# q, k and v in blocks of 128 channels, with the column lengths of a head summed over blocks and inverted in two groups

## The chip, the cores and the metric

The kernel runs on one core of one Trainium2 chip. The metric is the device time of one launch, in microseconds (us). A core has TensorE (PE, matrix products), VectorE (DVE), ScalarE (ACT), GpSimd (POOL) and SyncE (SP, which here only issues DMAs), with 128 partitions of on-chip memory. They run their own instruction streams and meet through semaphores.

## The reference

Four images of 192 channels and 64x64 pixels pass two layers. Layer 0 is a state-space scan, which the change leaves alone. Layer 1 is attention over the pixels, in 4 heads of 48 channels:

```python
qkv = einsum('bchw,oc->bohw', groupnorm(x), w_qkv) + b_qkv      # 576 channels
qkv = depthwise_conv_3x3(qkv, w_dw) + b_dw                      # each channel by itself, padding 1
q, k, v = split(qkv, 3, axis=1)                                 # 192 channels each
q, k = q / max(norm(q), 1e-12), k / max(norm(k), 1e-12)         # norm over the 48 channels of a head, per pixel
out = softmax(temperature * q^T k) v                            # per head, 4096 x 4096
x = x + einsum('bchw,oc->bohw', out, w_proj) + b_proj
```

## The kernel before

Each image passes four stages: `layer0_project`, `scan_and_attend`, `layer0_finish` and `layer1_project`. The attention of an image is done beside the stages of the next one, and for the last image in a stage of its own. It is cut into steps of 128 keys by 1024 queries: TensorE makes scores (L722), ScalarE takes their exponential (L756), TensorE multiplies with v (L737). In `layer1_project` (tiles named `l1pre`) of images 2 to 4 there are 64 such steps of the image before. Image 1 has none. A barrier ends each stage.

`layer1_project` is what the change touches. Its 576 channels are 6 blocks `j` of 96 (q in 0 and 1, k in 2 and 3, v in 4 and 5), a block on 96 partitions with its 4096 pixels. For a block:

- TensorE projects 8 chunks of 512 pixels (`project`, L1476), ScalarE moves them with a bias into a padded image `pad[j % 2]` (L1558).
- VectorE filters (`convolve`): 9 taps on each half image, 18 instructions of 2048 elements (L1664, L1667). For image 1 three of the nine taps come from TensorE instead (`first_taps`, L1493, with diagonal weights), which ScalarE moves to `qkv` (L1570), so that 12 instructions are left; block 0 always has 18.
- For q and k, ScalarE squares (L1588), TensorE sums over the channels of a head with a matrix of ones (L1505, four strips of 32 columns), ScalarE takes the root (L1592) and stores the lengths (L1596). SyncE loads them in another layout (L1406), VectorE clips and inverts (L1692, L1696, `invert`), SyncE stores the inverses (L1414) and loads them spread over a head's rows into `inv_b` (L1420). VectorE multiplies and splits the result into two half-precision parts `hi` and `lo` (`normalize`, L1702 to L1713), which SyncE stores (L1430).
- v is turned by TensorE (`turn_v`, L1518), moved by ScalarE to `vt` (L1615) and stored (L1622).

What sets the order is `plan()`, which TensorE and ScalarE both follow: for block `j`, first the lengths of block `j - 2`, then the projection of `j` with 5 attention steps between its chunks, the taps of TensorE if there are any, and 11 steps more (16 in all for each of the blocks 1 to 4). VectorE goes by blocks: `convolve(j)`, in whose second half `invert(j - 1)` stands, then `normalize(j - 1)`.

At the end the stage of images 2 to 4 also finishes the image before in 8 pieces: SyncE loads the attention's sums, the residual and the inverted denominators (`load_piece`, L1387 to L1394, four pieces ahead), VectorE multiplies (`scale`, L1687), TensorE projects (`finish`, L1528 and L1530, two tiles a piece), ScalarE moves the tile (L1630), SyncE stores it (L1444). The multiplications stand between the taps of block 5. Before the last piece is in, images 2 and 3 also load the next image, 3 MB (L1437).

## Time and profile before

| | |
|---|---|
| median of 3 runs | 7092.93 us (7088.94 to 7104.48) |
| the profiled execution | 7096.89 us, of which the span is 7095.1 us |
| PE, DVE, ACT, POOL busy | 78%, 73%, 57%, 26% |
| `layer1_project`, images 1 to 4 | 284.9, 373.4, 367.6, 353.1 us, 1379 us together |

The last row is read from the windows between the first instruction of the stage and that of the next stage. The whole page has shares over all stages. Timelines list instructions of one line that follow each other as one row: start and length in us, engine, line, instruction, tiles written and read, shape, count, and in brackets how long the engine stood idle before it and what released it.

### The profile page before, as it was taken

How to read it: one execution, taken by the hardware profiler on the slowest of the kernel's cores; microseconds unless marked ns; L12 is line 12 of the kernel's file. 1: busy time of each engine (PE TensorE's matmuls, PEld its weight loads, DVE VectorE, ACT ScalarE, POOL GpSimd, SP SyncE). 2: the span in 40 equal slices, each digit the busy share in tenths (PEclk: the TensorE clock that was granted, in tenths of full speed). 3: DMA queues.
4: the chain of work that ended last, by engine and by line, in shares of the span. 5: the costliest groups of instructions: out<-in, count | busy, mean ns of one | idle time of the engine just before them, and what ended most of it. 6: DMA issues, size and time to landing. Idle time of an engine off the chain costs nothing. (4 is left out here: it accounts for less than half of the span.)

```text
span 7095.1 us, 89154 instructions
## 1 busy us (share of the span) xinstructions
PE 5547.1 (78%) x35324; PEld 2253.2 (32%) x35324; DVE 5185.6 (73%) x3664; ACT 4049.6 (57%) x3964; POOL 1838.1 (26%) x838
## 2 busy tenths in 40 slices
PE   6322215867999988767999898768999898699997
PEld 2000002222333333222333333223333333235664
DVE  5899988877999887857999878867999879700001
ACT  3422211336888744436888645346888645277774
POOL 0365640002555500002655400003555400000000
PEclk8555557877999998877999999878999999799998
DMA  3433330235333232534434222524334321611223
GB/s 98 166 102 111 110 124 21 59 110 187 122 117 122 73 118 52 125 111 168 132 111 132 93 85 58 137 108 166 121 121 130 130 55 43 143 32 29 39 35 79
DMA packets 223334, 722.43 MB, mean 102 GB/s; under 512 B 43948, under 2 KB 51576, under 8 KB 201304
## 3 DMA queue, kind: packets, MB, share of 16 engines
q1 hardware_dynamic: 208464, 660.42, 31.2%
q10 hardware_dynamic: 14440, 56.20, 2.5%
q8 instruction: 280, 4.59, 0.3%
q14 instruction: 150, 1.23, 0.1%
HBM read 507.29 MB, written 209.19 MB: 101 GB/s over the span
## 5 line engine op out<-in xcount | busy, mean ns | idle before, releaser
L756 ACT ACTIVATE mix_p<-mix_ps_s,keep_temp 128x1024 f32<-128x1024 f32 x1664 | 1999.0, 1202 | 568.3 <-PE mix_ps_s L722 314.0
L1072 DVE TENSOR_TENSOR_SCAN mix_h<-mix_da,mix_carry,mix_ps_dbu 128x1024 f32<-128x1024 f32 x768 | 1802.0, 2346 | 115.6 <-ACT mix_da L1008 38.6
L1039 POOL TENSOR_TENSOR mix_hc<-mix_h,mix_bc 128x1024 f32<-128x1024 f32 x576 | 1360.4, 2362 | 942.1 <-DVE mix_ps_dbu L1056 936.4
L737 PE MATMUL mix_ps_o<-mix_p,mix_v 128*64 128x512 f32 x4608 | 1187.6, 594 | 12.5 <-ACT mix_o L780 12.5
L1008 ACT ACTIVATE mix_da<-image_or_replicas,keep_a 128x1024 f32<-128x1024 f32 x768 | 874.3, 1140 | 509.4 <-DVE mix_h L1072 509.3
L1039 POOL TENSOR_TENSOR mix_hc<-mix_h,batch_bc 128x1024 f32<-128x1024 f32 x192 | 453.1, 2360 | 2242.6 <-DVE mix_ps_dbu L1056 2208.9
L983 PE MATMUL mix_ps_y<-mix_hc,keep_sel 128*32 128x512 f32 x3072 | 465.1, 716 | 592.8 <-POOL mix_hc L1039 592.8
L1667 DVE SCALAR_TENSOR_TENSOR l1pre_qkv<-l1pre_pad,keep_dw,l1pre_qkv 96x2048 f32<-96x2048 f32 x354 | 812.2, 2339 | 3.5
L1056 DVE TENSOR_TENSOR mix_ps_dbu<-image_or_replicas,mix_bc 128x1024 f32<-128x1024 f32 x576 | 710.6, 1234 | 63.8 <-DVE mix_h L1072 5.0
L839 PE MATMUL mix_ps_o<-mix_p,mix_v 64*64 64x512 f32 x4096 | 691.2, 595 | 7.1 <-issue 7.1
L825 PE MATMUL mix_ps_s<-mix_q,mix_k 64*64 64x512 f16 x6144 | 636.2, 380 | 56.4 <-DMA mix_v<-scratch_v 44.1
L848 DVE COPY mix_o<-mix_ps_o 113x512 f32<-113x512 f32 x16 | 11.1, 692 | 834.8 <-PE mix_ps_o L839 834.8
L1259 DVE SCALAR_TENSOR_TENSOR l0post_acc<-l0post_pad,keep_le,l0post_acc 128x1024 f32<-128x1024 f32 (+1 forms) x448 | 476.8, 1125 | 2.3
L722 PE MATMUL mix_ps_s<-batch_q,batch_k 96*64 96x512 f16 x3072 | 405.9, 386 | 72.7 <-PEq L66 58.9
L418 PE MATMUL l0pre_ps_ps<-image_or_replicas,l0pre_in_proj 96*128 96x512 f32 x768 | 386.8, 667 | 94.6 <-ACT l0pre_z_silu L486 66.6
L1476 PE MATMUL l1pre_ps_ps<-image_or_replicas,l1pre_w_qkv 96*96 96x512 f32 x768 | 397.7, 673 | 25.4 <-DVE image_or_replicas L1642 25.4
L722 PE MATMUL mix_ps_s<-mix_q,batch_k 96*64 96x512 f16 x3072 | 396.8, 379 | 0.0
L737 PEld LDWEIGHTS mix_ps_o<-mix_p,mix_v 128*64 128x64 f32 x4608 | 322.7, 138 | 232.0 <-ACT mix_p L756 30.0
L983 PEld LDWEIGHTS mix_ps_y<-mix_hc,keep_sel 128*32 128x32 f32 x3072 | 79.2, 117 | 962.3 <-POOL mix_hc L1039 801.6
L825 PEld LDWEIGHTS mix_ps_s<-mix_q,mix_k 64*64 64x64 f16 x6144 | 293.5, 108 | 285.3 <-issue 87.1
L756 ACT ACTIVATE l0post_p<-l0post_ps_s,keep_temp 128x1024 f32<-128x1024 f32 x192 | 231.2, 1205 | 200.8 <-PE l0post_ps_s L722 200.7
L722 PEld LDWEIGHTS mix_ps_s<-batch_q,batch_k 96*64 96x64 f16 x3072 | 171.0, 111 | 404.1 <-issue 281.1
(186 smaller groups left out, 6042.3 us busy)
## 6 DMA issues: line engine op xcount, KB each, us to landing
image_or_replicas<-scratch_delta SPq DMA_DIRECT2D x192, 512.0 KB, 6.1
image_or_replicas<-scratch_du SPq DMA_DIRECT2D x192, 512.0 KB, 7.0
mix_bc<-scratch_bc SPq DMA_DIRECT2D x96, 512.0 KB, 5.7
scratch_u<-l0pre_u_conv SPq DMA_DIRECT2D x12, 2048.0 KB, 6.6
scratch_z<-l0pre_z_silu ACTq DMA_DIRECT2D x48, 512.0 KB, 3.8
mix_u<-scratch_u SPq DMA_DIRECT2D x192, 128.0 KB, 3.0
scratch_y<-mix_y SPq DMA_DIRECT2D x192, 128.0 KB, 2.4
l0post_y_in<-scratch_y SPq DMA_DIRECT2D x24, 1024.0 KB, 6.4
```

Source lines behind the costliest of these rows:

```text
L722: mm = pe.matmul(self.s_ps[keys * 64:(keys + 1) * 64, g % self.s_bufs, cols], self.k[kv][:, t * 128 + keys * 64:t * 128 + (keys + 1) * 64] ...
L737: mm = pe.matmul(self.o_ps[half * VROW:(half + 1) * VROW, i % self.o_bufs, :], self.v[:, kv, t, :], self.p[:, g % 3, half * BANK:(half + 1 ...
L756: act.activation(self.p[:, g % 3, :], self.s_ps[:, g % self.s_bufs, :], ACT.Exp, bias=self.keep["temp"][:, 1, h:h + 1], scale=self.keep["t ...
L825: mm = pe.matmul(self.s_ps[keys * 64:(keys + 1) * 64, g % self.s_bufs, half * BANK:(half + 1) * BANK], self.k[half * 64:(half + 1) * 64, k ...
L839: mm = pe.matmul(self.o_ps[half * VROW:(half + 1) * VROW, i % self.o_bufs, keys, :], self.v[keys * 64:(keys + 1) * 64, kv, t, :], self.p[k ...
L983: mm = pe.matmul(y_ps[strip:strip + GC, :], keep["sel"][:, :], hc[:, (2 * k + e) % RC, half * BANK:(half + 1) * BANK], start=(q == 0), sto ...
L1008: act.activation(da[:, s % RD, :], rep[:, i % 2, e, 0, :], ACT.Exp, scale=keep["a"][:, col:col + 1]).then_inc(da_ready, 1)
L1039: pool.tensor_tensor(hc[:, s % RC, :], h[:, s % RH, :], bc[q][:, 1, :], ALU.mult).then_inc(hc_ready, 1)
L1056: dve.tensor_tensor(dbu[:, :], rep[:, i % 2, e, 1, :], bc[q][:, 0, :], ALU.mult).then_inc(dbu_ready, 1)
L1072: dve.tensor_tensor_scan(h[:, s % RH, :], da[:, s % RD, :], dbu[:, :], carry[:, col:col + 1], ALU.mult, ALU.add).then_inc(h_ready, 1)
L1259: ins = dve.scalar_tensor_tensor(dst, src, w, dst, ALU.mult, ALU.add)
L1667: ins = dve.scalar_tensor_tensor(dst, src, w, dst, ALU.mult, ALU.add)
```

## The change

Blocks have 128 channels: block 0 is channels 0 to 127 of q, block 1 the other 64 of q with 64 of k, block 2 the other 128 of k, block 3 the first 128 of v, and block 4 the last 64 of v with its upper half image on partitions 0 to 63 and its lower half on 64 to 127. So block 4 has 4 chunks, 9 taps (6 for image 1), and an edge row copied between the halves. A head can now lie in two blocks. Its squares are summed in one PSUM bank over both, and all lengths of heads 0 to 4 (blocks 0 and 1) are inverted together in `convolve(2)`, those of heads 5 to 7 in `convolve(3)`. `normalize(0)` follows `convolve(2)`, and `normalize(1)` and `normalize(2)` follow `convolve(3)`. There are three buffers `qkv` for five blocks, and `vt` uses `inv_b` and `qkv[2]`. The 64 attention steps are dealt out by `UNTIL`. All eight `scale` stand behind the last tap. Tables are loaded in rows for the new blocks in `setup`.

```diff
+NBK = 5
+ROW_RUNS = [(0, 0, 96), (0, 96, 32), ...                       # 11 runs of rows
+HEAD_RUNS = [(h, c // 128, c % 128, ...                        # (head, block, row, rows), 10 runs
@@ setup
-            (keep["head_sum"][:, 0:2], io["head_sum"]),
-            (keep["dw"][:, :, :], io["dw"]),
+                for j, r, n in ROW_RUNS:
+                    p = first_channel(j, r) % CB
+                    sp.dma_start(dw[r:r + n, j, :], io["dw"][p:p + n, :, :].rearrange("p k j -> p (k j)")).then_inc(loaded, 16)
...
+                    sp.wait_ge(cleared, 1)
+                    for h, j, r, n in HEAD_RUNS:
+                        sp.dma_start(keep["head_sum"][r:r + n, j, 24 + h:25 + h], io["head_sum"][0:n, 0:1]).then_inc(heads, 16)
+                sp.wait_ge(heads, 16 * len(HEAD_RUNS))
@@ layer1_project
-        BEHIND = (att.steps - (NB - 2) * BESIDE) // (NB - 2)
+        UNTIL = [att.steps * n // 64 for n in (0, 17, 36, 51, 64)]
...
-                beside = BESIDE if 1 <= j < NB - 1 else 0
+                beside = BESIDE if 1 <= j < V1 else 0
...
-                yield "attend", range(g, g + behind)
+                yield "attend", range(g, UNTIL[j])
@@ SyncE
+                for i in range(2):
+                    cols = slice(0, counts[i] * KT)
+                    sp.wait_ge(len_stored, 16 * (firsts[i] + counts[i]))
+                    sp.dma_start(length[:, cols], heads_flat("len", i)).then_inc(len_in, 16)
+                    sp.wait_ge(inv_ready, i + 1)
+                    sp.dma_start(heads_flat("inv", i), length[:, cols]).then_inc(inv_stored, 16)
+                    sp.wait_ge(inv_stored, 16 * (i + 1))
+                    load_inverse(i)
+                    store_parts(i)
+                load_inverse(2)
...
+                store_parts(2)
+                if units:
+                    sp.wait_ge(den_inv, 1)
...
+                    for i in range(FIN):
+                        load_piece(sp, i)
@@ TensorE, lengths
-                        for s in range(4):
-                            mm = pe.matmul(ss_ps[s * 32:(s + 1) * 32, :], keep["head_sum"][:, :],
-                                           sq[:, s // 2, s % 2 * BANK:(s % 2 + 1) * BANK], start=True, stop=True)
+                        for i in range(4):
+                            for of in ((0,), (0, 1), (1,))[j]:
+                                strip = of * 64 + half * 32
+                                mm = pe.matmul(ss_ps[strip:strip + 32, :], keep["head_sum"][:, j, 24 - 8 * i:56 - 8 * i],
+                                               sq[:, i // 2, i % 2 * BANK:(i % 2 + 1) * BANK],
+                                               start=(j == of and i == 0), stop=(j == of + 1 and i == 3))
@@ ScalarE, taps of TensorE and values
-                    if j >= QB:
-                        act.wait_ge(lo_ready, 2 * (j - QB + 1))
+                    if j >= 3:
+                        act.wait_ge(lo_ready, 2 * (j - 2))
...
+                    if j == V0 and g == 0:
+                        act.wait_ge(vt_ones, 2)
@@ VectorE
-                        if half == 1 and k == (5 if taps_of(j) else 3) and 1 <= j <= NQK:
-                            invert(j - 1)
+                        if half == 1 and k == (6 if taps_of(j) else 4) and j in (2, 3):
+                            invert(j - 2)
+                        if k == 3 and j == V1 and units:
                             dve.wait_ge(den_in, 16)
                             dve.reciprocal(den[:, :], den[:, :]).then_inc(den_inv, 1)
-                        if j == NB - 1 and k % 2 == 1:
-                            scale(half * 4 + k // 2)
...
+                for j in range(NBK):
                     convolve(j)
-                    if 1 <= j <= NQK:
-                        normalize(j - 1)
+                    if j == 2:
...
+                        normalize(0)
+                    if j == 3:
+                        normalize(1)
+                        normalize(2)
+                for i in range(PIECES):
+                    scale(i)
```

How it moves the instructions, for images 2 to 4. On VectorE, from the filter of block 1 to that of block 2, before:

```order
L1664 TENSOR_SCALAR l1pre_qkv<-l1pre_pad,keep_dw 96x2048 x2
L1667 SCALAR_TENSOR_TENSOR l1pre_qkv<-l1pre_pad,keep_dw,l1pre_qkv 96x2048 x6
L1692 TENSOR_SCALAR l1pre_length<-l1pre_length 128x64
L1696 RECIPROCAL l1pre_inv<-l1pre_length 128x64
L1667 SCALAR_TENSOR_TENSOR l1pre_qkv<-l1pre_pad,keep_dw,l1pre_qkv 96x2048 x10
L1702 TENSOR_TENSOR l1pre_qkv<-l1pre_qkv,l1pre_inv_b 96x2048 x2
L1708 CAST l1pre_hi<-l1pre_qkv 96x2048 x2
L1713 TENSOR_TENSOR l1pre_lo<-l1pre_qkv,l1pre_hi 96x2048 x2
```

and now, from block 1 through block 2:

```order
L1733 TENSOR_SCALAR l1pre_qkv<-l1pre_pad,keep_dw 128x2048 x2
L1736 SCALAR_TENSOR_TENSOR l1pre_qkv<-l1pre_pad,keep_dw,l1pre_qkv 128x2048 x16
L1733 TENSOR_SCALAR l1pre_qkv<-l1pre_pad,keep_dw 128x2048 x2
L1736 SCALAR_TENSOR_TENSOR l1pre_qkv<-l1pre_pad,keep_dw,l1pre_qkv 128x2048 x8
L1756 TENSOR_SCALAR l1pre_len_rows<-l1pre_len_rows 128x160
L1758 RECIPROCAL l1pre_len_rows<-l1pre_len_rows 128x160
L1736 SCALAR_TENSOR_TENSOR l1pre_qkv<-l1pre_pad,keep_dw,l1pre_qkv 128x2048 x8
L1781 MEMSET l1pre_pad 64x66
L1764 TENSOR_TENSOR l1pre_qkv<-l1pre_qkv,l1pre_inv_b 128x2048 x2
L1770 CAST l1pre_hi<-l1pre_qkv 128x2048 x2
L1775 TENSOR_TENSOR l1pre_lo<-l1pre_qkv,l1pre_hi 128x2048 x2
```

The inversion stood behind 8 taps of block 1 and needed block 0 alone. It now stands behind 28 taps, 10 of them of block 2, and needs the lengths of block 1 too. On ScalarE, behind the fifth attention step of the projection of block 2, before:

```order
L756 ACTIVATE l1pre_p<-l1pre_ps_s,keep_temp 128x1024 x12
L1588 ACTIVATE l1pre_sq<-l1pre_qkv 96x1024 x2
L1592 ACTIVATE l1pre_len_rows<-l1pre_ps_ss 128x512
L1596 DMA scratch_len<-l1pre_len_rows 4x512 x2
L1588 ACTIVATE l1pre_sq<-l1pre_qkv 96x1024 x2
L1592 ACTIVATE l1pre_len_rows<-l1pre_ps_ss 128x512
L1596 DMA scratch_len<-l1pre_len_rows 4x512 x2
```

and now:

```order
L770 ACTIVATE l1pre_p<-l1pre_ps_s,keep_temp 128x1024 x13
L794 ACTIVATE l1pre_o<-l1pre_ps_o 113x512
...
L770 ACTIVATE l1pre_p<-l1pre_ps_s,keep_temp 128x1024 x2
L1639 ACTIVATE l1pre_sq<-l1pre_qkv 128x1024 x4
L1646 ACTIVATE l1pre_len_rows<-l1pre_ps_ss 64x512
L1650 DMA scratch_len<-l1pre_len_rows 8x512 x5
```

Three more exponentials (the fifth step's own is in both counts) and the attention's store stand ahead of the squares of block 1. Their roots and stores, once for each half image, are now once for both blocks. On VectorE at the stage's end, before:

```order
L1664 TENSOR_SCALAR l1pre_qkv<-l1pre_pad,keep_dw 96x2048
L1667 SCALAR_TENSOR_TENSOR l1pre_qkv<-l1pre_pad,keep_dw,l1pre_qkv 96x2048
L1687 TENSOR_TENSOR l1pre_p<-l1pre_p 96x1024
L1667 SCALAR_TENSOR_TENSOR l1pre_qkv<-l1pre_pad,keep_dw,l1pre_qkv 96x2048 x2
L1687 TENSOR_TENSOR l1pre_v<-l1pre_v 96x1024
```

and now:

```order
L1733 TENSOR_SCALAR l1pre_qkv<-l1pre_pad,keep_dw 128x2048
L1736 SCALAR_TENSOR_TENSOR l1pre_qkv<-l1pre_pad,keep_dw,l1pre_qkv 128x2048 x3
L1745 RECIPROCAL l1pre_len_rows<-l1pre_len_rows 128x128
L1736 SCALAR_TENSOR_TENSOR l1pre_qkv<-l1pre_pad,keep_dw,l1pre_qkv 128x2048 x5
L1750 TENSOR_TENSOR l1pre_p<-l1pre_p 96x1024
L1750 TENSOR_TENSOR l1pre_v<-l1pre_v 96x1024
```

The inversion of the denominators moved from block 4 into the last block, and the pieces' multiplications from between the taps to behind them.

## Rows read from the trace of the kernel before

**Rows 1.** Windows: length, busy us per engine, clock, DMA share, GB/s.
```profile
1193.70:1478.60 284.90, 226.40 (x562) 84.28 (x562) 230.83 (x124) 89.43 (x130) 14.98 (x24) 0.83 0.29 73
2681.80:3055.20 373.40, 284.16 (x1186) 105.55 (x1186) 298.79 (x161) 161.35 (x180) 1.71 (x6) 0.84 0.40 98
5832.50:6185.60 353.10, 281.76 (x1186) 105.02 (x1186) 298.87 (x161) 161.37 (x180) 1.71 (x6) 0.85 0.38 95
```

**Rows 2.** Timeline of VectorE, second image: start, us, line, shape, [idle before].
```profile
2702.25 1.34 DVE L1664 TENSOR_SCALAR l1pre_qkv<-l1pre_pad,keep_dw 96x2048 f32<-96x2048 f32 x1 [11.99 <-ACT l1pre_pad L1558]
...
2742.91 2.60 DVE L1664 TENSOR_SCALAR l1pre_qkv<-l1pre_pad,keep_dw 96x2048 f32<-96x2048 f32 x2
...
2762.39 0.20 DVE L1692 TENSOR_SCALAR l1pre_length<-l1pre_length 128x64 f32<-128x64 f32 x1 [3.32 <-DMA l1pre_length<-scratch_len]
...
2762.62 0.55 DVE L1696 RECIPROCAL l1pre_inv<-l1pre_length 128x64 f32<-128x64 f32 x1
...
2785.63 4.48 DVE L1702 TENSOR_TENSOR l1pre_qkv<-l1pre_qkv,l1pre_inv_b 96x2048 f32<-96x2048 f32 x2
...
2796.82 2.60 DVE L1664 TENSOR_SCALAR l1pre_qkv<-l1pre_pad,keep_dw 96x2048 f32<-96x2048 f32 x2
```

**Rows 3.** Timeline of ScalarE, second image.
```profile
2746.73 1.21 ACT L756 ACTIVATE l1pre_p<-l1pre_ps_s,keep_temp 128x1024 f32<-128x1024 f32 x1 [0.52 <-PE l1pre_ps_s L722]
...
2747.84 1.99 ACT L1588 ACTIVATE l1pre_sq<-l1pre_qkv 96x1024 f32<-96x1024 f32 x2
...
2758.30 1.00 ACTq L1596 DMA_DIRECT2D scratch_len<-l1pre_len_rows  x2
...
2783.45 1.20 ACT L756 ACTIVATE l1pre_p<-l1pre_ps_s,keep_temp 128x1024 f32<-128x1024 f32 x1 [0.30 <-PE l1pre_ps_s L722]
```

**Rows 4.** Timeline of TensorE, second image.
```profile
2755.67 1.94 PE L1505 MATMUL l1pre_ps_ss<-l1pre_sq,keep_head_sum 96*32 96x512 f32 x8 [3.86 <-ACT l1pre_sq L1588]
...
2757.54 6.52 PE L1476 MATMUL l1pre_ps_ps<-image_or_replicas,l1pre_w_qkv 96*96 96x512 f32 x8
...
2805.58 1.06 PE L1505 MATMUL l1pre_ps_ss<-l1pre_sq,keep_head_sum 96*32 96x512 f32 x8 [2.33 <-ACT l1pre_sq L1588]
```

**Rows 5.** Timeline of SyncE's DMA issues, second image.
```profile
2760.49 0.35 SPq L1406 DMA_DIRECT2D l1pre_length<-scratch_len  x1
```

**Rows 6.** DMA issues: tile, queue, count, size, median us to landing.
```profile
l1pre_inv_b<-scratch_inv SPq DMA_DIRECT2D x32, 768.0 KB, 9.1
```

**Rows 7.** VectorE's timeline at the stage's end, second image.
```profile
2950.44 0.94 DVE L1678 RECIPROCAL l1pre_len_rows<-l1pre_len_rows 128x128 f32<-128x128 f32 x1
...
3055.36 0.69 DVE L255 BATCH_NORM_STATS2 l0pre_chunk_stats<-image_or_replicas 96x6 f32<-96x512 f32 x1 [33.35 <-issue]
```

**Rows 8.** SyncE's timeline at the stage's end.
```profile
2953.09 0.34 SPq L1387 DMA_DIRECT2D l1pre_p<-scratch_o  x1
```

**Rows 9.** Window of ten microseconds at the stage's end.
```profile
2970.00:2980.00 10.00, 8.16 (x12) 2.86 (x12) 6.40 (x4) 0.68 (x1) 0.00 (x0) 0.58 1.00 261
```

**Rows 10.** ScalarE's timeline at the stage's end.
```profile
3030.86 1.26 ACT L1630 ACTIVATE l1pre_sq<-l1pre_ps_ps,keep_chan 96x512 f32<-96x512 f32 x2 [15.94 <-DMA out<-l1pre_sq]
...
3039.41 0.68 ACT L1630 ACTIVATE l1pre_sq<-l1pre_ps_ps,keep_chan 96x512 f32<-96x512 f32 x1 [1.89 <-PE l1pre_ps_ps L1530]
```

**Rows 11.** ScalarE's timeline, first image.
```profile
1254.70 2.00 ACT L1588 ACTIVATE l1pre_sq<-l1pre_qkv 96x1024 f32<-96x1024 f32 x2 [1.32 <-DVE l1pre_qkv L1667]
...
1302.88 0.68 ACT L1570 ACTIVATE l1pre_qkv<-l1pre_ps_f,keep_dw 96x512 f32<-96x512 f32 x1 [1.89 <-PE l1pre_ps_f L1493]
```

**Rows 12.** TensorE's timeline, first image.
```profile
1282.08 20.76 PE L1493 MATMUL l1pre_ps_f<-l1pre_pad,l1pre_diag 96*96 96x512 f32 x48
```

**Rows 13.** VectorE's timeline, first image's end.
```profile
1455.60 11.88 DVE L1667 SCALAR_TENSOR_TENSOR l1pre_qkv<-l1pre_pad,keep_dw,l1pre_qkv 96x2048 f32<-96x2048 f32 x5
...
1478.59 0.69 DVE L255 BATCH_NORM_STATS2 l0pre_chunk_stats<-image_or_replicas 96x6 f32<-96x512 f32 x1 [11.11 <-PEq L66]
```

**Rows 14.** SyncE's timeline, setup.
```profile
9.74 10.56 SPq L139 DMA_DIRECT2D keep_a<-in_a_log  x16
```

More of the change, by code:

```diff
@@ L1328, in layer1_project @@
         b_qkv, b_dw, b_proj = keep["dw"][:, 9, :], keep["dw"][:, 10, :], keep["chan"][:, 2, :]
-        HALF = L // 2
+        head_runs = [[run for run in HEAD_RUNS if run[1] == j] for j in range(NQK)]
+        rows_in = [sum(len(runs) for runs in head_runs[:j + 1]) for j in range(NQK)]
+        part_runs = [[("q", 0, 0, 128)], [("q", 128, 0, 64), ("k", 0, 64, 64)], [("k", 64, 0, 128)]]
+        parts = [2 * sum(len(runs) for runs in part_runs[:j + 1]) for j in range(NQK)]
         PIECES = NCH if units else 0
@@ L1343, in layer1_project @@
                      [piece(v_flat, 0), piece(v_flat, 1), piece(w_flat, 0)],
-                     [piece(inv_b, i) for i in range(3)],
-                     [piece(pad_flat, i) for i in range(3)]]
+                     [piece(pad_flat, i) for i in range(3)],
+                     [piece(qkv[0:CB, 0, :], i) for i in range(3)]]
             fin_o, fin_r, fin_x1 = ([views[i][k].rearrange("p (k l) -> p k l", k=NCB) for i in range(FIN)] for k in range(3))
@@ L1363, in plan @@
             g = 0
-            for j in range(NB):
-                beside = BESIDE if 1 <= j < NB - 1 else 0
-                behind = (att.steps - g - beside if j == NB - 2 else BEHIND) if 1 <= j < NB - 1 else 0
+            for j in range(NBK):
+                beside = BESIDE if 1 <= j < V1 else 0
                 if j >= 2:
@@ L1381, in load_piece @@
             if i == 2:
-                sp.wait_ge(unit, 2 * NQK)
+                sp.wait_ge(conv, V0 + 1)
             if i == 3:
-                sp.wait_ge(conv, NB - 1)
+                sp.wait_ge(tile_done, tail_tile["turn", V0, KT // 4 - 1] + 1)
             if i >= FIN:
@@ L1402, in _, with load_inverse @@
                     att.load(sp, i)
[L1403 to L1415 removed]
+                def load_inverse(j):
@@ L1470, in project @@
                         pe.wait_ge(x_norm, NCB)
-                    for c in range(NCH):
+                    n = chunks_of(j)
+                    for c in range(n):
                         t = j * NCH + c
@@ L1475, in project @@
                         for k in range(NCB):
-                            mm = pe.matmul(ps[0:CB, t % 2, :], w_qkv[:, k, j * CB:(j + 1) * CB],
-                                           x[:, k, c * BANK:(c + 1) * BANK], start=(k == 0), stop=(k == NCB - 1))
+                            if j < V1:
+                                mm = pe.matmul(ps[:, t % 2, :], w_qkv[:, k, j * 128:(j + 1) * 128],
+                                               x[:, k, c * BANK:(c + 1) * BANK], start=(k == 0), stop=(k == NCB - 1))
+                            else:
+                                for half in range(2):
+                                    col = half * HALF + c * BANK
+                                    mm = pe.matmul(ps[half * 64:(half + 1) * 64, t % 2, :], w_qkv[:, k, j * 128:j * 128 + 64],
+                                                   x[:, k, col:col + BANK], start=(k == 0), stop=(k == NCB - 1))
                         mm.then_inc(tile_done, 1)
-                        for s in share(c, NCH, len(steps)):
+                        for s in share(c, n, len(steps)):
                             att.tensor(pe, steps[s])
@@ L1646, in convolve @@
                 def convolve(j):
[L1650 removed]
+                    order = [(k, half) for half in range(1 if j == V1 else 2) for k in range(9) if k not in taps_of(j)]
                     last = {}
[L1652 removed]
+                    if j >= 3:
+                        dve.wait_ge(lo_ready, 2 * (j - 2))
+                    for k, half in order if j == 0 else sorted(order):
                         n = H // 2
                         r0 = half * n
[L1655 removed]
+                        dst = qkv[:, slot[j], r0 * W:(r0 + n) * W].rearrange("p (r w) -> p r w", w=W)
                         src = pad[:, j % 2, r0 + k // 3:r0 + k // 3 + n, k % 3:k % 3 + W]
```

265 lines of the change are left out of this document (140 added, 125 removed).

## The prediction, made before the changed kernel ran

> **What bounds the kernel now.** I read the windows first: the four `layer1_project` stages are 1379 us, with VectorE busy 0.80 to 0.85 of each and TensorE about 0.8 [rows 1]. Then VectorE's timeline, since the change takes work from it. In images 2 to 4 it waits in each block for the lengths, 3.3 us in the block shown [rows 2]. So it is nearly the bound but not quite: the chain of TensorE and ScalarE, which do the attention steps, the squares and the projection in one fixed order, closes each cycle. Then the stage's end: VectorE's last tap is long done when the next stage starts, it was idle for 33 us before it [rows 7], ScalarE waited 16 us for a store, and the DMA engines were full [rows 9, 10]. So three things bound the stage in turn: VectorE with the attention chain until the last block, then the DMAs and TensorE's finishing tiles. The reader is to see that less work for VectorE shortens only the first.
>
> **VectorE's work.** Shapes go from 96 to 128 partitions at the same elements; the row of the trace nearest by shape is the 96-partition one and I take the same durations. Both ends: nothing dearer, or in proportion to partitions (a third more, which would undo the change; nothing speaks for it, since on this engine the time follows the 2048 elements). A block by 18 taps is 42.7 us from start to multiplication, less the wait of 3.3 and the inversion of 0.7: 38.7 [rows 2]. Block 0 takes 40.7, so nine taps on one half alone 20.3. A normalisation takes 11.2 [rows 2]. Gone are one block, half a block and one normalisation: 38.7 + 20.3 + 11.2 = 70 us for each of images 2 to 4. For image 1 (12 taps a block, six alone 14.2 by [rows 13]) about 53.
>
> **What takes the place of it, images 2 to 4.** I lay the new order out on the clock of image 2's stage, which begins at 2681.8.
>
> Attention chain. A step takes 1.21 + 0.52 = 1.73 us [rows 3]. 17 steps instead of 16 precede the squares of block 0, which start at 2747.8 + 1.7 = 2749.6. Before, squares of a half took 2.0 us and the four sums ran side by side, 1.06 us at 2.4 GHz [rows 3, 4]. Now the four chunks add up in one strip one after another: 4 x 0.86 = 3.4 us (a matmul of 512 columns in this type, at 2.4 GHz: 24 of them, two records each, took 20.76 [rows 12]; the four of two chunks at 1.2 GHz took 6.52 [rows 4]). Block 1 has two strips side by side, so 3.4 again. Bounds: 1.06, and 6.8 at 1.2 GHz. Squares and sums of a block: 2.0 + 3.4 + 2.3 + 3.4 = 11.1, TensorE is free at 2760.7. Projection with five steps took 25.9 from its first matmul to the fifth exponential, with two chunks at 1.2 GHz [rows 3, 4]; at 2.4 GHz half of those 6.52 less, 22.8: 2783.5. 14 steps more are 24.2, and the store of a finished attention unit between them about 2: 2809.7. Squares and sums of block 1 end at 2821.9. Root and five stores at 0.5 [rows 3] end at 2825.4, and SyncE loads 1.2 later and has the lengths 1.9 later (2760.49 to 2762.39 [rows 2, 5]): 2828.5.
>
> VectorE. Block 1 ends at 2742.9 + 38.7 = 2781.6, the tenth tap of block 2 at 2803.3. There stands the inversion, so a new wait of **25 us**, and behind it are the other eight taps, `normalize(0)` and everything later. It goes on 1.3 + 18.1 to 2847.9, `normalize(0)` to 2859.1, ten taps of block 3 to 2879.8.
>
> Second lengths. The projection of block 3 starts at 2821.9, loses 1.5 to ScalarE's five stores, ends with step five at 2846.2, ten steps to 2863.5, sums to 2875.7, root, three stores and load to 2881.2. VectorE waits 1.4 there. Eight taps to 2900.3, `normalize(1)` to 2911.5. `inv_b` is one buffer, and SyncE loads it again only behind the store of `lo`: issue and landing 9.1 [rows 6] make a second new wait of 10. `normalize(2)` ends at 2932.7, the last block at 2954.0, with the inverted denominators at 2942.1.
>
> So of 70 us VectorE keeps about 35: the wait for the lengths (25) and for `inv_b` (10) take the rest. Against the old last tap at 3022, which had eight multiplications in between, this is earlier by 68, but the pieces now come behind.
>
> The end. From the inverted denominators to the first load of a piece 2.65 [rows 7, 8]: 2944.8. Before, from that load (2953.1) to the landing of the store that ScalarE waited for (3030.9) were 77.8 us [rows 8, 10], with the DMA engines full from 2970 [rows 9]. At the 261 GB/s of that window the new order moves the same pieces, image and stores, without the last `hi` and `lo` (1.6 MB, -6), with the second values' store (2.1 MB, +8), and without the pause between the first piece and the others, which I put at 6 (0 to 10): 74. So 3019. The last tiles end 9.2 later, as before; then no values are turned, and a piece's store of about 4 and the barrier of about 4 are left, where before 15.3 us passed behind the last tile [rows 7, 10]. New start of the next stage: 3036 against 3055.4: **-20 us** each for images 2 and 3.
>
> Image 4 has no next image to load. 16 tiles at 2.58 (1.89 + 0.68 [rows 10]) from 2955, with a slow start and four turned tiles, end near 3005, and the DMAs let the last one end near 3010. With store and barrier 3018 against 3034.9 (353.1 [rows 1] from the same start): **-17**.
>
> The Trainium skill (DMA: Bandwidth & Descriptors, Queues, rings and completion order) says that each DMA engine takes the queues it has work for in turn. By it the first values' store on ScalarE's queue would hold the pieces on SyncE's queue back early on, though their sum stays; no row here separates the two queues.
>
> **Image 1.** No attention. The chain of TensorE and ScalarE took 48.9 from the squares of block 0 to the last taps' unloading: taps 20.8, projection 8 x 1.73 = 13.8, so 14.3 for the lengths [rows 11, 12]. Squares of block 0 start at 1254.7. Sums at 1.2 GHz first, 14.5 in all, projection 13.7, taps 20.7: 1304.6 (before 1303.6). Sums 12.7, root, five stores and load: lengths at 1323.9, VectorE's wait 3; four taps, `inv_b` in at 1336.5, `normalize(0)` to 1347.7. Now a wait that the old order did not have: block 3 shares a buffer with block 0, so ScalarE can't unload the taps before 1347.7, and ends at 1358.9. Lengths at 1377.2, `normalize(1)` 1390.7 to 1401.9, `inv_b` again, `normalize(2)` 1411.9 to 1423.1, six taps 14.3: 1437.4, and 11.1 to the next stage [rows 13]: 1448.5 against 1478.6, **-30**.
>
> **Setup.** 21 more DMAs, minus two. The sixteen with short runs took 10.56, so 0.66 each [rows 14]; at 0.45 to 0.66 that is 8.6 to 12.5 less what the old end of the stage waited for anyway, I take **+8**. [...]
>
> **Sum.** -30 - 20 - 20 - 17 + 8 = -79 us. From the execution's 7096.9 us that is 7018; the median is 4 lower than that execution, so 7014.
>
> **Rivals.**
> A, the waits are smaller than laid out and the end is not bound by DMAs as I think. If the lengths come 10 us sooner and the DMAs keep the rate of a plain store, images 2 to 4 gain 35 to 45 each: -30 - 120 + 8 = -142, 6951. For it: the full DMA share is also a backlog that began late. Against: the bytes don't shrink.
> B, the chain is slower. If each of the six sums runs at 1.2 GHz, as one of the two shown did after 3.9 us of idleness, they cost 6.8 instead of 3.4: +20 in the stage, and the end moves by as much. Images 2 to 4 then gain about nothing, image 1 about 20: -12 to -30, 7070. The other clock level, 1.06 us after 2.3 us of idleness, speaks against; the gaps between the new sums are 2.4. The Trainium skill (TensorE: Matmul & The Clock Gate, What's actually happening) has the slow clock as the default which activity releases. By it the longer sums would keep it fast.
> C, slower. The mechanism is the single wait in block 2. All eight multiplications, the first finishing tile and the first piece stand behind VectorE's last block and no longer between its taps. Once the first load of a piece comes later than 2965, the stage loses. Sums at 1.2 GHz, and block 1's two strips one after another (6.8 more on each half): 2944.8 + 34 = 2979, each of the three images +14, image 1 -10: +40 with setup, 7133. For it: two levels of the clock in the rows. Against: strips ran side by side before.
> D, within 0.2%: B with half its price more.
>
> **Chances.** Forecast, -40 to -115 us: 0.58. A: 0.18. B, a gain of 15 to 40: 0.10. D: 0.06. C: 0.08. A measurement of this kernel can't tell less than 0.2% (14 us) from no change. Faster 0.86, same 0.06, slower 0.08. The range of 8 in 10 goes from 6940 (A's end) to 7066 (into B).
>
> **What would show it.** VectorE's busy time 70 us less in each stage of images 2 to 4. An idle time of 20 to 30 us ahead of the first inversion in them, little ahead of the second, and 10 ahead of the last normalisation's multiplication. The first load of a piece 8 us sooner after the stage's start. The sums of squares at 3.4 us a half. Stages of 255, 354, 348 and 336 us. I am wrong if the inversion doesn't wait, if the stage's end isn't full of DMAs, or if the clock falls in the sums.

## The result, and the profile after

| | before | after |
|---|---|---|
| median (us) | 7099.35 | 7062.01 |
| lowest to highest | 7088.94 to 7104.48 | 7055.18 to 7064.51 |
| ratio, 95% interval | | 0.9949 [0.9934, 0.9963] |
| span profiled (us) | 7095.1 | 7060.2 |

Faster by 37 us where 79 were forecast; a second measurement gave 0.9961 [0.9947, 0.9975]. The windows of the four `layer1_project` stages after, as [rows 1] with the third image's stage added:

```profile
1203.50:1482.50 279.00, 176.65 (x442) 73.00 (x442) 179.35 (x95) 65.99 (x107) 17.84 (x23) 0.82 0.29 75
2689.50:3047.30 357.80, 262.48 (x1138) 100.82 (x1138) 230.89 (x125) 142.49 (x166) 5.97 (x8) 0.87 0.39 103
4255.40:4606.40 351.00, 260.00 (x1138) 100.61 (x1138) 230.92 (x125) 142.28 (x165) 6.01 (x8) 0.88 0.39 105
5812.60:6154.20 341.60, 260.17 (x1138) 100.22 (x1138) 230.90 (x125) 142.41 (x165) 6.00 (x8) 0.88 0.38 98
```

VectorE's work fell by 51 us in image 1 and 68 in image 2, as forecast. The stages fell by 5.9, 15.6, 16.6 and 11.5 only, where 30, 20, 20 and 17 were forecast. Around them 15 us were lost: 9.8 up to the first stage, 4.8 net between and behind the others, whose instructions are the same. The first load of a piece in image 2 comes 280.7 us after the stage's start; it was 271.3 before, and 263 was forecast. VectorE's timeline, second image after, answers to [rows 2, 7]:

```profile
2793.99 1.35 DVE L1733 TENSOR_SCALAR l1pre_qkv<-l1pre_pad,keep_dw 128x2048 f32<-128x2048 f32 x1 [4.27 <-ACT l1pre_pad L1601]
...
2838.94 0.24 DVE L1756 TENSOR_SCALAR l1pre_len_rows<-l1pre_len_rows 128x160 f32<-128x160 f32 x1 [25.50 <-DMA l1pre_len_rows<-scratch_len]
...
2892.04 0.21 DVE L1756 TENSOR_SCALAR l1pre_len_rows<-l1pre_len_rows 128x96 f32<-128x96 f32 x1 [1.55 <-DMA l1pre_len_rows<-scratch_len]
...
2942.27 4.49 DVE L1764 TENSOR_TENSOR l1pre_qkv<-l1pre_qkv,l1pre_inv_b 128x2048 f32<-128x2048 f32 x2 [18.91 <-DMA l1pre_inv_b<-scratch_inv]
...
2963.32 0.95 DVE L1745 RECIPROCAL l1pre_len_rows<-l1pre_len_rows 128x128 f32<-128x128 f32 x1
2964.18 11.80 DVE L1736 SCALAR_TENSOR_TENSOR l1pre_qkv<-l1pre_pad,keep_dw,l1pre_qkv 128x2048 f32<-128x2048 f32 x5
2977.45 1.22 DVE L1750 TENSOR_TENSOR l1pre_p<-l1pre_p 96x1024 f32<-96x1024 f32 x1 [1.47 <-DMA l1pre_p<-scratch_rden]
```

The three forecast waits are there: 25.5 at the first inversion (forecast 25), 1.55 at the second (1.4), and the one at `inv_b`, 18.9 instead of 10. All eight multiplications of pieces come behind the last tap (2976). In image 1 `inv_b` is waited for three times:

```profile
1351.30 4.49 DVE L1764 TENSOR_TENSOR l1pre_qkv<-l1pre_qkv,l1pre_inv_b 128x2048 f32<-128x2048 f32 x2 [5.82 <-DMA l1pre_inv_b<-scratch_inv]
...
1413.26 4.49 DVE L1764 TENSOR_TENSOR l1pre_qkv<-l1pre_qkv,l1pre_inv_b 128x2048 f32<-128x2048 f32 x2 [10.29 <-DMA l1pre_inv_b<-scratch_inv]
...
1441.96 4.49 DVE L1764 TENSOR_TENSOR l1pre_qkv<-l1pre_qkv,l1pre_inv_b 128x2048 f32<-128x2048 f32 x2 [17.54 <-DMA l1pre_inv_b<-scratch_inv]
```

SyncE's DMA issues tell how long each of these loads took. In image 1:

```profile
1337.96 1.26 SPq L1431 DMA_DIRECT2D l1pre_inv_b<-scratch_inv  x3
...
1395.56 1.71 SPq L1431 DMA_DIRECT2D l1pre_inv_b<-scratch_inv  x4
...
1425.61 4.38 SPq L1431 DMA_DIRECT2D l1pre_inv_b<-scratch_inv  x3
```

From the first issue to VectorE's multiplication are 13.3, 17.7 and 16.4 us. The forecast had 9.1 for each.

### The profile page after: what moved, and what is told of

The parts are those of the page before. It is cut to its first block and busy times, and to the rows that moved or that the text cites. A ratio compares the mean times of both kernels' runs of the same rounds, so it can differ in the third digit from the quotient of the medians.

```text
span 7060.2 us, 88306 instructions
## 1 busy us (share of the span) xinstructions
PE 5432.5 (77%) x35060; PEld 2209.8 (31%) x35060; DVE 4931.9 (70%) x3540; ACT 3971.6 (56%) x3897; POOL 1853.7 (26%) x843
## 5 line engine op out<-in xcount | busy, mean ns | idle before, releaser
L751 PE MATMUL mix_ps_o<-mix_p,mix_v 128*64 128x512 f32 x4608 | 1187.2, 594 | 12.5 <-ACT mix_o L794 12.5
L1070 DVE TENSOR_TENSOR mix_ps_dbu<-image_or_replicas,mix_bc 128x1024 f32<-128x1024 f32 x576 | 710.5, 1234 | 59.9
L853 PE MATMUL mix_ps_o<-mix_p,mix_v 64*64 64x512 f32 x4096 | 611.9, 595 | 10.4 <-issue 10.4
L1736 DVE SCALAR_TENSOR_TENSOR l1pre_qkv<-l1pre_pad,keep_dw,l1pre_qkv 128x2048 f32<-128x2048 f32 x267 | 613.0, 2343 | 3.2
L862 DVE COPY mix_o<-mix_ps_o 113x512 f32<-113x512 f32 x16 | 11.1, 692 | 829.0 <-PE mix_ps_o L853 829.0
L839 PE MATMUL mix_ps_s<-mix_q,mix_k 64*64 64x512 f16 x6144 | 533.7, 380 | 48.9 <-DMA mix_v<-scratch_v 40.9
L839 PEld LDWEIGHTS mix_ps_s<-mix_q,mix_k 64*64 64x64 f16 x6144 | 270.6, 108 | 310.2 <-issue 216.9
L1209 PE MATMUL l0post_ps_ps<-l0post_acc,keep_w_out 128*96 128x512 f32 x384 | 186.3, 623 | 127.2 <-DVE l0post_acc L1273 127.2
```

The costliest lines, as they stand in the source:

```text
L751: mm = pe.matmul(self.o_ps[half * VROW:(half + 1) * VROW, i % self.o_bufs, :], self.v[:, kv, t, :], self.p[:, g % 3, half * BANK:(half + 1 ...
L839: mm = pe.matmul(self.s_ps[keys * 64:(keys + 1) * 64, g % self.s_bufs, half * BANK:(half + 1) * BANK], self.k[half * 64:(half + 1) * 64, k ...
L853: mm = pe.matmul(self.o_ps[half * VROW:(half + 1) * VROW, i % self.o_bufs, keys, :], self.v[keys * 64:(keys + 1) * 64, kv, t, :], self.p[k ...
L1070: dve.tensor_tensor(dbu[:, :], rep[:, i % 2, e, 1, :], bc[q][:, 0, :], ALU.mult).then_inc(dbu_ready, 1)
L1736: ins = dve.scalar_tensor_tensor(dst, src, w, dst, ALU.mult, ALU.add)
```

## The experiments

Theory 1: VectorE's waits lie one for one on the path to the stage's end, through its last tap. Its main rival: the end is set by the DMAs or the attention. "Stages" below are images 1 to 4; times of runs measured together are compared directly, others by their ratio to before.

**The changed kernel again**

> The changed kernel itself, run beside the next three as their base, and to see what scatters. Every theory: ratio to the kernel before 0.993 to 0.997. The four stages of layer1_project within 1 us of 279.0, 357.8, 351.0 and 341.6; the third of the stages that the change leaves alone (3.6 us longer than before in the first trace) shows whether that is scatter (it would come back within 1 us of the old length) or a property of the new program (3 to 4 us again).

7065.3 us. Stages 280.3, 359.0, 354.8, 340.4. The third stage came 3.8 longer, where at most 1 was expected, and a later kernel with the same instructions there shows 359.0. So a difference of 4 us in one stage says nothing, and in the third up to 8. The time between the stages of images 1 and 2 was 1208.1 (1207.0 in the first trace, 1203.2 before), but 1200.7 and 1209.0 in later kernels: it scatters, and isn't shown to be a property of the program.

**Attention steps moved behind the squares**

```
-        UNTIL = [att.steps * n // 64 for n in (0, 17, 36, 51, 64)]
+        UNTIL = [att.steps * n // 64 for n in (0, 14, 22, 38, 64)]
```

> Attention steps moved behind the squares: 14, 22 and 38 steps in place of 17, 36 and 51 stand before the squares of blocks 0, 1 and 2. Theory 1 (the wait of 25.5 us at the first inversion lies on the path to the end of the stage, one for one): that wait falls to 0 to 5 us in images 2 to 4, the first load of a piece comes at 255 to 260 us after the stage's start instead of 280.7, each of the three stages is 18 to 25 us shorter, image 1 is unchanged; 55 to 75 us less than the changed kernel, about 7000. Rival 2 (the end is set by what doesn't depend on VectorE: the attention's last steps at 231 us after the start, and the full DMA engines): the wait goes, but it comes back at the inverted denominators and the pieces; under 20 us in all, about 7045. Rival 3 (TensorE's steps crowd behind the last projection and make block 4's image late): VectorE waits 10 to 20 us at block 4 instead, gain 20 to 40.

6999.6 us, 0.9868 [0.9851, 0.9884]: 66 less than the changed kernel. Stages 280.9, 337.5, 336.9, 320.6; the first load of a piece at 260.1 in image 2. VectorE at the first inversion there:

```profile
2807.75 0.24 DVE L1756 TENSOR_SCALAR l1pre_len_rows<-l1pre_len_rows 128x160 f32<-128x160 f32 x1 [6.03 <-DMA l1pre_len_rows<-scratch_len]
```

Nineteen of 25.5 us are gone (3.5 came back at the second inversion, which now waits 5.0), and each of the stages of images 2 to 4 is shorter by 18 to 22 than in the run before: theory 1.

**A second buffer for the inverse lengths of block 2**

```
+        inverse_of = [inv_b, inv_b, pad[:, 1, :, :].rearrange("p r w -> p (r w)")[:, 0:L]]
...
+                    if j == 2:
+                        sp.wait_ge(conv, V0 + 1)
```

with `load_inverse(2)` ahead of `store_parts(1)`.

> The inverse lengths of block 2 go into the second padded image's buffer, free from block 3's last tap on, so their load is issued there, ahead of the hi and lo stores of block 1. Theory 1 (the wait of 17.5 to 18.9 us before the last normalisation lies on the path in all four images): it falls to 2 to 6 us, each stage is 12 to 16 us shorter, 50 to 60 us in all, about 7007. Rival 2 (end set by the DMAs and not by VectorE): image 1 gains its 13, images 2 to 4 nothing, about 7048. Rival 4 (the load is slow since it shares the engines with the stores of hi and lo): the wait stays over 10 us, or the cast to hi waits for the stores instead; 10 to 25 us in all.

7003.8 us, 0.9875 [0.9858, 0.9891]: 62 less. Stages 263.2, 342.2, 340.4, 324.2. VectorE's last normalisation, image 2:

```profile
2893.41 4.49 DVE L1768 TENSOR_TENSOR l1pre_qkv<-l1pre_qkv,l1pre_pad 128x2048 f32<-128x2048 f32 x2 [0.96 <-DMA l1pre_pad<-scratch_inv]
2899.76 2.36 DVE L1774 CAST l1pre_hi<-l1pre_qkv 128x2048 f16<-128x2048 f32 x2 [1.86 <-DMA scratch_k<-l1pre_lo]
```

Theory 1 again: 16 us off the waits, 14 to 17 off each stage.

**The same load earlier in the same buffer**

```
                     load_inverse(i)
+                    if i == 1:
+                        load_inverse(2)
                     store_parts(i)
-                load_inverse(2)
```

> The third load of inverse lengths stands on SyncE ahead of the hi and lo stores of block 1, in the same buffer: issued when the multiplication of block 1 is done, 8 us sooner. If the late issue is what costs, the wait of 17.5 to 18.9 us falls by 8 us and each stage by as much, 25 to 32 us in all, about 7033. If the sharing of the DMA engines with the stores costs (rival 4), the load lands in 10 to 11 us instead of 16.5 and the wait falls by 12 to 14 us. If only the size of the load (2 MB in place of 1.5) and its pieces cost, landing stays at 16 to 17.

7017.2 us, 0.9896 [0.9878, 0.9914]: 48 less. Stages 269.1, 351.5, 344.0, 327.7. The last normalisation in image 2:

```profile
2923.57 4.49 DVE L1765 TENSOR_TENSOR l1pre_qkv<-l1pre_qkv,l1pre_inv_b 128x2048 f32<-128x2048 f32 x2 [6.93 <-DMA l1pre_inv_b<-scratch_inv]
```

The waits fell from 17.5 to 7.1 in image 1 and from 18.9 to 6.9 in image 2. In image 1 the issue comes 7.7 us sooner after the stage's start, and the load takes 13.7 us instead of 16.3: both the late issue and the stores ahead of it cost, the late issue more. Two moved lines give more than the whole change did.

**Denominators inverted between the last normalisations**

```
                         normalize(1)
+                        if units:
+                            dve.wait_ge(den_in, 16)
+                            dve.reciprocal(den[:, :], den[:, :]).then_inc(den_inv, 1)
                         normalize(2)
```

> The denominators are inverted between the last two normalisations, where VectorE waits 18 us for the inverse lengths anyway, and the first two pieces are loaded ahead of the stores of block 2. Theory 1b (the late first piece, 280 us after the stage's start, is what the end hangs on, one for one, as the two runs before this one suggest): the first load comes near 250, the four pieces are in when VectorE's last tap ends at 286, so the end is 10 to 17 us sooner in images 2 and 3 and 5 to 12 in image 4: 25 to 45 us in all, about 7030. Rival 5 (the end hangs on VectorE's last tap, 286 after the start, and from there on TensorE's sixteen finishing tiles and the loads of the second four pieces, and the first load of a piece only moved with it): the first load moves by 30 us and the end by under 5 us each.

The inversion in block 4 is gone, and the first two pieces are loaded ahead of block 2's stores. 7061.3 us, 0.9948 [0.9931, 0.9965]: no gain. In image 2 the first load of a piece came at 257.3 instead of 280.7, the stage's end at 362.9 instead of 357.8. VectorE's timeline:

```profile
2974.39 4.74 DVE L1739 SCALAR_TENSOR_TENSOR l1pre_qkv<-l1pre_pad,keep_dw,l1pre_qkv 128x2048 f32<-128x2048 f32 x2
2979.05 1.22 DVE L1750 TENSOR_TENSOR l1pre_p<-l1pre_p 96x1024 f32<-96x1024 f32 x1
...
2998.63 1.22 DVE L1750 TENSOR_TENSOR l1pre_p<-l1pre_p 96x1024 f32<-96x1024 f32 x1 [14.96 <-DMA l1pre_p<-scratch_rden]
```

Four pieces are ready at the last tap, and then VectorE waits 15 us for the fifth, whose buffer comes free only behind the first piece's tiles. The last tap ends 288.6 us after the stage's start (286.5 in the changed kernel). Rival 5: the end hangs on the last tap.

**The next image loaded earlier**

```
+                if more:
+                    load_next()
                 store_parts(2)
```

> The next image (3 MB) is loaded ahead of block 2's hi and lo stores, as soon as the projections have read the old one, and not between the last pieces. If it is the next image that makes the end of images 2 and 3 longer than that of image 4 (77 and 72 us from the first piece's load to the next stage, 61 in image 4), they come to 61 to 65 and both stages are 9 to 15 us shorter, image 4 unchanged, image 1 within 3: 20 to 30 us in all, about 7040. Rival: the load takes its 15 us ahead of the stores and the inverted denominators instead, the first load of a piece comes 8 to 15 us later and the gain is gone (-5 to +5 in all).

7035.6 us, 0.9907 [0.9890, 0.9923]. Stages 280.8, 347.0, 344.1, 340.7: from the first piece's load to the next stage 64.6 and 60.4 in images 2 and 3, where they were 77.1 and 72.1. The first load came only 2 to 5 us later. The image's 3 MB cost 12 us at the end, and nearly nothing 75 us earlier.

**Inverse lengths in halves**

```
+                    for i in range(2):
+                        cols = slice(i * HALF, (i + 1) * HALF)
                         for h, _, r, n in head_runs[j]:
```

> Each load of inverse lengths in two halves of the image, so that VectorE begins with the first while the second comes. If the time of the load is its bytes (2 MB at about 150 GB/s, 13 us), the first half is in after 7 us and the waits in image 1 (5.8, 10.3, 17.5) and the last one in images 2 to 4 (18 to 19) each fall by 5 to 7 us: 30 to 40 us in all, about 7030. If it is a cost by DMA (three or four for each block now, two before), doubling their number makes the waits no shorter or longer: 0 to +15.

7047.1 us, 0.9931 [0.9914, 0.9947]. Stages 267.7, 358.0, 351.3, 336.2. Image 1 gains 11: its waits became 2.2, then 3.4 and 2.5, then 11.8 and 2.2. In image 2 the last one became 12.5 and 2.0, a net 4.5, and the first piece's load came 4.6 sooner; the end didn't, within the scatter. Half of what was expected.

**Table of heads on ScalarE's queue**

```
-                    for h, j, r, n in HEAD_RUNS:
-                        sp.dma_start(keep["head_sum"][r:r + n, j, 24 + h:25 + h], io["head_sum"][0:n, 0:1]).then_inc(heads, 16)
...
+                    for h, j, r, n in HEAD_RUNS:
+                        act.dma_start(keep["head_sum"][r:r + n, j, 24 + h:25 + h], io["head_sum"][0:n, 0:1]).then_inc(heads, 16)
```

> The ten small loads of the table of heads in the setup go out on ScalarE's queue beside SyncE's. If their issue on SyncE (4.8 us) is what the setup got longer by, the first load of the image comes 4 to 5 us sooner and so does all behind it: -4 to -5, about 7058. If the setup's end waits for the landing of something else, under 2.

7067.3 us, 0.9949 [0.9932, 0.9966]; the image's first load at 30.2 instead of 32.2 (25.4 before). The setup is 2.0 us shorter for 4.8 us of issues that left SyncE, and the time shows nothing of it.

**Both waits gone, and a best version.** First the moved steps and the second buffer together:

> The steps moved (14, 22, 38) and the second buffer for the inverse lengths of block 2, together. Theory 1 (both waits stand one behind the other on VectorE's way to the end): the gains of the two runs add up, 66 + 61 = 127 us under the changed kernel, about 6938; first load of a piece 240 to 246 after the stage's start, stages of 263, 321, 321 and 305. Rival 6 (with VectorE that early the attention, whose last step ends 231 after the start in every run so far, becomes the bound: the denominators can't be inverted before about 240): VectorE waits at the inversion of the denominators for them, the first load comes at 246 to 252, 100 to 115 in all, about 6955.

6948.5 us, 0.9793 [0.9778, 0.9808]: by the ratios 119 us less than the changed kernel, where 127 were expected; the intervals leave about 10 either way. Stages 262.9, 321.8, 316.4, 307.3: their sum is 126 less than in the changed kernel's second run. The first load of a piece comes 242.3, 240.7 and 242.2 after the stage's start. The two gains add up.

Then with the next image behind the stores of block 1, halves, the table of heads on ScalarE's queue, and:

```
+        UNTIL = [att.steps * n // 64 for n in (0, 14, 20, 33, 64)]
...
-                        if k == 3 and j == V1 and units:
+                        if k == 5 and j == V1 and units:
...
-                pool.wait_ge(unit, 2 * NQK)
+                pool.wait_ge(unit, 4)
```

> Both, and: 20 and 33 steps instead of 22 and 38 before the squares of blocks 1 and 2; the inverse lengths in halves; the next image loaded behind the stores of block 1; the table of heads on ScalarE's queue; GpSimd fills the first values' buffer one normalisation earlier; the denominators inverted two taps later. If the parts add up: image 1 about 258, images 2 and 3 about 306, image 4 about 303, about 6895. If the attention's end is the bound, images 2 and 3 gain only the next image's 12 us and image 4 nothing over the run before: about 6925.

6903.1 us, 0.9725 [0.9711, 0.9738]. Its windows:

```profile
1203.70:1458.80 255.10, 176.92 (x442) 73.36 (x442) 179.80 (x95) 66.21 (x106) 17.78 (x23) 0.85 0.31 82
2667.80:2977.50 309.70, 257.49 (x1138) 98.71 (x1138) 229.17 (x125) 142.39 (x166) 6.15 (x8) 0.92 0.45 119
4183.90:4489.10 305.20, 256.88 (x1138) 98.54 (x1138) 229.88 (x125) 142.20 (x166) 6.08 (x8) 0.93 0.45 120
5693.30:5997.10 303.80, 258.41 (x1138) 100.42 (x1138) 229.85 (x125) 142.44 (x165) 6.04 (x8) 0.93 0.41 110
```

VectorE waits for no lengths in image 2 any more, but for the denominators of the attention:

```profile
2902.37 0.95 DVE L1750 RECIPROCAL l1pre_len_rows<-l1pre_len_rows 128x128 f32<-128x128 f32 x1 [5.79 <-DMA l1pre_len_rows<-scratch_den]
```

The last tap now ends 10 us sooner in image 4 (240.6 after the stage's start instead of 250.6), but the first load of a piece only 4 (238.2 instead of 242.2), and the stage is 3.4 shorter. TensorE's last product of the attention ends 226 to 232 us after the stage's start in all traces with the new blocks, so this fits an end of the attention that is now nearly the bound. But the time, 6903, lies nearer to the 6895 of gains that add up than to the 6925 of that bound, and no run moved the attention's end itself.

**The load by itself, in the kernel before**

```
-                    for i in range(2):
+                    for i, r, n in (((0, 0, 48), (1, 48, 48), (1, 96, 32)), ((0, 0, 16), (0, 16, 32), (1, 48, 48), (1, 96, 32)))[j % 2]:
```

> The kernel before, with 128 rows of inverse lengths loaded instead of 96 (the last 32 are read by nobody): in three DMAs (48, 48, 32 rows) for blocks 0 and 2, in four (16, 32, 48, 32) for blocks 1 and 3. It measures the load by itself in the old surroundings, where VectorE has 13 us of taps before it needs it. If the bytes cost, the last DMA of a block lands 12 to 14 us after its issue (median 9.1 for one of two before) and the kernel's time stays within 15 us of before, or VectorE shows a small new wait. If it is the number of DMAs, the blocks with four are 2 to 4 us later than those with three. If it is the new surroundings (the stores of hi and lo on the same queue just ahead of it), the landing stays at 9 to 11.

1.0004 [0.9994, 1.0014]. The slowest DMA of a block lands 12.6 us after its issue with three (image 1, block 0), 11.4 with four; before, with two DMAs of 48 rows and 1.5 MB, 10.4. From the first issue to the last landing it is 13.5 and 12.7 us, where it was 10.7. So a third more of bytes costs 2 to 3 us, and four DMAs are not later than three.

Then with four other forms (rows 16, 48, 48, 16; 32, 48, 48; 128; 32, 32, 32, 32) in the same line:

> The kernel before, with the load of inverse lengths of each block in another form, 128 rows each: block 0 as 16, 48, 48 and 16 rows (the changed kernel's form for its block 1), block 1 as 32, 48 and 48 (its block 2), block 2 as one DMA of 128, block 3 as four of 32. (Some rows get another head's lengths; the time alone counts.) In the changed kernel the form 16, 48, 48, 16 took 17.7 us from first issue to last landing, where 16, 32, 48, 32 took 12.5 in the run before. If the form is what costs, block 0 takes 17 to 18 here too, and the form with 32, 48 and 48 about 13.4 (then the 16.4 of the changed kernel's last load came from the stores of hi and lo just ahead of it). If the surroundings cost, block 0 takes 12 to 13.5 like the others. One DMA of 128 rows: 10.5 to 13.

One execution, of which only the trace is read. Image 1, blocks 0, 1, 2 and 3 (us from each DMA's issue):

```profile
DMA to landing us min/median/max: 4.1/12.1/16.2
DMA to landing us min/median/max: 4.7/7.9/12.8
DMA to landing us min/median/max: 6.7/6.7/6.7
DMA to landing us min/median/max: 4.2/7.4/10.3
```

All move 2 MB. The form 16, 48, 48, 16 is slow here too, in the old surroundings: 17.5 us from its first issue to its last landing, as against 17.7 in the changed kernel. The form 32, 48, 48 takes 13.6; in the changed kernel it took 16.3, behind the stores. One DMA of one head's row takes 6.7.

**One DMA for each block in the changed kernel**

```
-                        src = dram["inv"][h:h + 1, :].partition_broadcast(n).rearrange("p a l -> p (a l)")
-                        sp.dma_start(inv_b[r:r + n, :], src).then_inc(inv_b_in, 16)
+                    src = dram["inv"][16 * j:16 * j + 16, :].unsqueeze(1).broadcast_to([16, 8, L])
+                    sp.dma_start(inv_b[:, :], src).then_inc(inv_b_in, 16)
```

> The changed kernel with each load of inverse lengths as one DMA over 128 rows: the inverse lengths stand in DRAM six times for each head, so that every group of eight channels has its own row. The store of them becomes five and three DMAs in place of one and one, and the reciprocals run over 256 columns instead of 160 and 96. If the form of the load (three or four DMAs of 16 to 48 rows) is what the waits for it come from (one DMA of 128 rows took 6.7 us by itself, the forms of the changed kernel 13.5 to 17.6): the last load lands in 7 to 9 us, the waits of 5.8, 10.3 and 17.5 in image 1 fall to 0 to 3, 0 to 4 and 8 to 10, that of 18 to 19 in images 2 to 4 to 9 to 11; less 2 to 3 for the dearer store: 30 to 45 us in all, about 7028. If it is the stores of hi and lo ahead of the last load in the queue, the last wait stays at 15 or more and the gain is under 15 us.

7065.8 us, 0.9954 [0.9940, 0.9967]: nothing, where 30 to 45 us were expected. The median landing is 12.8, not 6.7: 12.0 to 13.0 for the first two loads of a stage, 15.6 to 16.1 for the last, behind the stores. The waits in image 1 are 7.2, 7.2 and 16.9. So the number of DMAs alone isn't what costs. This load differs from the fast one in its source, 16 rows of 16 KB where that one read a single row, and in the kernel around it; no run separates the two.

The same in the best version, in place of the halves:

> The best version so far with this load in place of the one in halves. If the load's form still costs there (3 and 4 us at block 1 of image 1, the next stage behind them), image 1 is 4 to 8 us shorter and images 2 to 4 by 0 to 3, since there the attention's end is the bound: 5 to 15 us, about 6893. If nothing is left to gain on this side: within 5 us, and the dearer store may cost 2 to 3 for each of four stages.

6910.6 us, 0.9740 [0.9727, 0.9753]: no better than the version with halves, which stays the best.

## Why the prediction was off

The direction and the order of the waits were right, and the time lay in the range, near its upper end. Two steps failed: the price of the load of `inv_b`, and the path to the stage's end. The profiled execution gained 35 us where 79 were forecast. Of the 44 that are missing, 24 are in image 1, 13 in images 2 to 4 and 7 around the stages. The 13 are so few by luck. Point by point:

- **VectorE's work.** 70 us forecast in image 2, 68 measured [rows 1]; 128 partitions cost no more than 96: right.
- **Lengths.** In 149.4 us after the stage's start (forecast 146.7), the second 202.5 (199.4). A half's sums took 3.63 at full clock, near the forecast (3.4), but 5.32 twice and 5.15 once in image 2, at a granted clock of 0.68. The prediction named a fall of the clock in the sums as a sign that it was wrong. It came, and it is rival B's mechanism, at 5 of its 20 us.
- **The landing of `inv_b`: the step that failed in image 1.** The 9.1 was the median over two DMAs, and I used it for a block. The pair needed 10.8 already before (0.4 + 10.4), and the new load moves a third more and goes in worse forms, the last time behind stores. From the first inversion to `normalize(0)` 12.6 us were forecast and 16.4 measured, from the second inversion to `normalize(1)` 13.5 and 20.2, and the wait of `normalize(2)` was 17.5 instead of 10. These are 18 of the 24 by which image 1's stage (279.0, forecast 254.8) was missed, and the halves show that they count: with 11.6 us less of these waits the stage was 11.3 shorter. Another 3 are behind the last tap: 14.4 from there to the next stage, forecast 11.1, and 11.9 in the run that loads the next image earlier. In image 2 the landing makes the last wait 18.9 instead of 10.
- **T0, the first load of a piece.** Forecast 263 after the stage's start, measured 280.7: 3 for the lengths, 10 for `inv_b` (9 at its last wait, 1 at the one before), 1 in instructions behind them, and 3 because it took 5.9 us from the issue of the denominators' store to the first piece's load. It took 1.7 before and in the early-denominators run, where the stores of the values, `hi` and `lo` don't stand close ahead of it.
- **The end: the path that failed in images 2 to 4.** The prediction let the end follow from T0 by the bytes of the DMAs: 74 us from T0 to the landing of the waited store. Measured were 59.9 (2970.2 to 3030.1). I had read the DMA-full window [rows 9] as a bound on bytes. The early-denominators run shows that T0 can come 23 us sooner and the end not at all; the next image's bytes cost 12 us of it. What the end does follow is VectorE's last tap. In image 4, which loads no next image, 53 to 57 us lie between the last tap and the next stage in every kernel with the new blocks but the two best, while the last tap lies anywhere from 251 to 288; in the two best, with a tap at 241 and 242, they are 63. The prediction's error in this term, 14, hid the one in T0, 18: image 2's stage came out 3.6 from its forecast by two errors of opposite sign.
- **Image 4.** 341.6, forecast 336: the same late last tap (286.6) with 55 us behind it.
- **Setup.** 6.9 us to the first load, forecast 8: right.
- **Rest.** 8 us around the stages that no term had; within the scatter shown by the kernels here.
- **Rivals.** A's earlier lengths didn't come. The gain of 37 us lies in B's band (15 to 40), just outside the forecast's (40 to 115), but B's mechanism gave 5 us of what is missing. C's point, T0 283 us after the stage's start, was all but reached (280.7), and the stage was still 15.6 shorter: that point rested on the same oversized tail.
- **Sums.** Three slips, of 0.2 to 1 us: 25.9 less half of 6.52 is 22.6 and not 22.8, squares and sums of 11.1 from 2809.7 end at 2820.8 and not 2821.9, and image 1's 14.5 + 13.7 + 20.7 from 1254.7 end at 1303.6 and not 1304.6. None changes a reading.

ScalarE's turned values waited 37 us for GpSimd's fill in image 2, which I hadn't listed; nothing shows that it cost time.

## What to carry over

When work is taken off the engine that is nearly the bound, write down what each of its new waits hangs on, and put a landing there for the whole set of DMAs that the consumer needs, from first issue to last landing, never a median over single ones. A change of this kind is half done until the order around it is moved as well: here the change gave 37 us, and moved steps, a second place for one load and an earlier next image, with some smaller edits, another 160. A full DMA window says that transfers are running, not that they set the end: move a transfer, or the first one, and see. And a term that comes out right can be two errors that cancel: check the points in between, here the first load and the last tap.

## What the hardware showed

- A load of 2 MB of repeated rows took 6.7 to 7.2 us as one DMA from one row, 10.3 to 10.8 as four of 32 rows, and 16.2 to 16.4 as 16, 48, 48 and 16 rows, all in the kernel before; as one DMA from 16 rows it took 12.0 to 13.0 in the changed kernel, where no stores were ahead. Each is the slowest DMA from its own issue. Rate in one window while one row was read, and in one while the 16, 48, 48, 16 form ran (the run with four forms):

```profile
1374.00:1376.00 2.00, 2.00 (x6) 0.78 (x5) 2.00 (x2) 0.97 (x2) 0.00 (x0) 1.00 1.12 475
...
1285.00:1288.00 3.00, 3.00 (x9) 1.14 (x8) 3.00 (x2) 1.37 (x2) 0.00 (x0) 1.00 0.99 131
```

Both have the DMA engines full (1.12 and 0.99), at 475 and 131 GB/s. In these windows the busy share says nothing of the rate. The Trainium skill (DMA: Bandwidth & Descriptors, Why a DMA increments its semaphore by 16 and not by 1) has the number of DMA engines follow from the slowest dimension, all 16 for any multiple of 16 rows. By it none of these forms would be short of engines; the full share agrees, and so the difference lies elsewhere.

- TensorE's clock in the two sums of block 0 in image 2 and in the first of block 1, windows of the changed kernel:

```profile
2758.40:2763.70 5.30, 5.30 (x8) 1.06 (x8) 5.30 (x4) 0.00 (x0) 0.00 (x0) 0.68 0.00 0
2765.80:2771.10 5.30, 5.29 (x9) 1.11 (x9) 5.30 (x4) 0.00 (x0) 0.00 (x0) 0.68 0.00 0
2822.90:2826.50 3.60, 3.60 (x16) 0.83 (x16) 0.00 (x0) 0.00 (x0) 0.00 (x0) 1.00 0.00 0
```

1.00 is 2.4 GHz and 0.50 is 1.2. 0.68 lies between, and the clock changed inside the sums: from 2758.4 to 2760.4 it was 0.76, then 0.50 to 2762.0, then 0.75. TensorE was busy until 2756 and idle for 2.3 and 2.1 us ahead of the two slow sums, and for 3.3 us ahead of the fast one. So the length of the idle time just ahead didn't decide, and what did isn't shown.
